# A reordered front, b2 on a later semaphore, and the float16 rounding of h2 on VectorE

## The diff under test

The DMA of b2 moves behind those of the first two experts' weights and to the semaphore ld_x3; o_wT's goes to ld_wk. In the front, s0 is computed ahead of the folds of the keys, the routing's transposes ahead of a tile, the scores ahead of the selected values, and the low parts of the values ahead of a tile; ScalarE and GpSimd follow with the context's parts. GpSimd's split of w0[1] waits for z1_ready and its low parts of wk wait for y_lo. In the loop, VectorE makes h2_hi (a copy with rounding to float16) right ahead of h2_lo, and ScalarE no longer does. The product with b2 moves from expert 1 to expert 3, and acc starts from xs[2] in the first accumulation.

```diff
@@ -263,12 +263,12 @@
             for j in range(4):
                 load(sp, f"ld_cT{j}", cT_nat[:, :, j * 512:(j + 1) * 512], ctxT[:, :, j * 512:(j + 1) * 512])
             load(sp, "ld_v1", v_wT, v_wT_in)
-            load(sp, "ld_v1", o_wT_nat, o_wT_in)
+            load(sp, "ld_wk", o_wT_nat, o_wT_in)
             load(sp, "ld_wk", wk_nat, Wkv[:, :, 0:1024])
             load(sp, "ld_wv1", wv_nat[:, :, 512:1024], Wkv[:, :, 1536:2048])
-            load(sp, "ld_v1", b2n[0:E2, :], b2)
             for e in range(2):
                 sp.dma_start(w0_nat[e % 2], w0[e]).then_inc(sem(f"w0_{e % 2}"), 16)
+            load(sp, "ld_x3", b2n[0:E2, :], b2)
             load(sp, "ld_x3", wq_sb[:], Wq)
             load(sp, "ld_x3", wide[:, W_NK:], wide_in[W_NK:].partition_broadcast(128))
             load(sp, "ld_x3", wout_sb[:], Wout)
@@ -354,11 +354,12 @@
                 ins.then_inc(sem("w0_split"), 1)
 
 
+            low_cT(2)
+            low_cT(3)
             split_w0(0)
-            low_cT(2)
+            pool.wait_ge(sem("z1_ready"), 1)
             split_w0(1)
-            low_cT(3)
-            pool.wait_ge(sem("y_ready"), 3)
+            pool.wait_ge(sem("y_lo"), 1)
             pool.wait_ge(sem("wk_hi"), 1)
             for t in range(CT):
                 for j in range(2):
@@ -494,19 +495,15 @@
                 last.then_inc(sem("mk_ps"), 1)
 
             turn_y(0)
-            pe.wait_ge(sem("ld_mk"), ndma["ld_mk"])
-            fold_k(0)
-            fold_k(1)
-
-
             pe.wait_ge(sem("s0_in"), 2)
             o = bank(4, 0, D)
             mm(o, r0T, w_inT, stop=False)
             mm(o, ones[0:1, 0:S], rows[0:1, R_BIN:R_BIN + D], start=False, stop=False)
             pe.wait_ge(sem("s0_in"), 3)
             mm(o, wt0, u0, start=False).then_inc(sem("s0_ps"), 1)
-            fold_k(2)
-            fold_k(3)
+            pe.wait_ge(sem("ld_mk"), ndma["ld_mk"])
+            for i in range(4):
+                fold_k(i)
 
 
             turn_y(1)
@@ -526,11 +523,11 @@
                 mm(bank(K1_BANKS[i + 1]), yT[:], v_wT[:, 4 * i:4 * i + 4, :].rearrange("p a b -> p (a b)"))\
                     .then_inc(sem("v_ps"), 1)
 
-            fill(1)
             pe.wait_ge(sem("w_ready"), 2)
             for j in range(3):
                 last = tr(ps[0:E1, 3, j * S:(j + 1) * S], sel[:, j, :])
             last.then_inc(sem("rT_ps"), 1)
+            fill(1)
             pe.wait_ge(sem("diag_ready"), 2)
             for i, part in enumerate((kn_hi, kn_lo)):
                 pe.wait_ge(sem("kn_lo"), 4)
@@ -542,6 +539,14 @@
             for s in range(K1):
                 last = mm(bank(5, 256 + s * S, S), rT_sb[0:E1, s * S:(s + 1) * S], rT_sb[0:E1, 2 * S:3 * S])
             last.then_inc(sem("g_ps"), 1)
+            pe.wait_ge(sem("qbd_ready"), 2)
+            pe.wait_ge(sem("kS_ready"), 1)
+            for s in range(K1):
+                for g in range(2):
+                    if (s, g) == (0, 1):
+                        pe.wait_ge(sem("v_lo"), 1)
+                    rh, rl = (q[:, 4 * g:4 * g + 4, :].rearrange("p a b -> p (a b)") for q in (qbd_hi, qbd_lo))
+                    mm3(bank(2 * s + g), kS_hi[:, s, :], kS_lo[:, s, :], rh, rl).then_inc(sem("sc1_ps"), 1)
             pe.wait_ge(sem("v_lo"), 2)
             pe.wait_ge(sem("g_ready"), 1)
             for s in range(K1):
@@ -549,12 +554,6 @@
                     last = mm(bank(5, s * 256, 256), diag[:, e, s, :], v_hl[:, e].rearrange("p a b -> p (a b)"),
                               start=(e == 0), stop=(e == E1 - 1))
             last.then_inc(sem("vS_ps"), 1)
-            pe.wait_ge(sem("qbd_ready"), 2)
-            pe.wait_ge(sem("kS_ready"), 1)
-            for s in range(K1):
-                for g in range(2):
-                    rh, rl = (q[:, 4 * g:4 * g + 4, :].rearrange("p a b -> p (a b)") for q in (qbd_hi, qbd_lo))
-                    mm3(bank(2 * s + g), kS_hi[:, s, :], kS_lo[:, s, :], rh, rl).then_inc(sem("sc1_ps"), 1)
             fill(2)
             pe.wait_ge(sem("vS_ready"), 1)
             for s in range(K1):
@@ -598,7 +597,7 @@
 
             def down0(e):
                 if e >= 2:
-                    pe.wait_ge(sem("acc0_ready"), e - 1)
+                    pe.wait_ge(sem("acc0_ready"), e - 1 if e != 3 else 3)
                 pe.wait_ge(sem("h2_ready"), e + 1)
                 for t in range(FT2):
                     w = slice(F2 + t * 128, F2 + (t + 1) * 128)
@@ -611,13 +610,15 @@
                 n_fill = fills_of(e) if e < E2 else 0
                 if e < E2:
                     up0(e)
-                if e == 1:
+                fill(n_fill - n_fill // 3)
+                if e == 2:
 
                     pe.wait_ge(sem("w_ready"), 3)
+                    pe.wait_ge(sem("acc0_ready"), 1)
                     tr(ps[0:E2, 2, 384:512], wgt[:]).then_inc(sem("rT_ps"), 1)
-                fill(n_fill - n_fill // 3)
-                if e == 1:
+                if e == 3:
                     pe.wait_ge(sem("rT_ready"), 2)
+                    pe.wait_ge(sem("ld_x3"), ndma["ld_x3"])
                     mm(bank(3, 128, D), rT_sb[0:E2, 0:S], b2n[0:E2, :]).then_inc(sem("b2_ps"), 1)
                 if e >= 1:
                     down0(e - 1)
@@ -1095,15 +1096,15 @@
             for e in range(E1):
                 ins = ts(diag[:, e, 0, :], bank(5, 384, 128), sel[:, 0, e:e + 1], ALU.mult)
             ins.then_inc(sem("diag_ready"), 1)
-            fill(1)
-            dve.wait_ge(sem("g_ps"), 1)
-            tt(gmask, bank(5, 256, 256).rearrange("p (s q) -> p s q", s=K1), bc(causal, 1, K1), ALU.mult)\
-                .then_inc(sem("g_ready"), 1)
             for i in range(2):
                 dve.wait_ge(sem("v_hi"), i + 1)
                 o = v_hl[:, 4 * i:4 * i + 4]
                 tt(o[:, :, 1, :], bank(K1_BANKS[i + 1]).rearrange("p (e d) -> p e d", e=4), o[:, :, 0, :], ALU.subtract)\
                     .then_inc(sem("v_lo"), 1)
+            fill(1)
+            dve.wait_ge(sem("g_ps"), 1)
+            tt(gmask, bank(5, 256, 256).rearrange("p (s q) -> p s q", s=K1), bc(causal, 1, K1), ALU.mult)\
+                .then_inc(sem("g_ready"), 1)
             fill(1)
             dve.wait_ge(sem("g_ready"), 1)
 
@@ -1155,23 +1156,29 @@
             acc = xs[0]
 
             def h2_low(e):
+                dve.wait_ge(sem("gelu_done"), FT2 * (e + 1))
+                if e >= 2:
+                    dve.wait_ge(sem("down0_ps"), e - 1)
+                dve.tensor_copy(h2_hi[e % 2], h2_32[e % 2]).then_inc(sem("h2_hi"), 1)
                 dve.wait_ge(sem("h2_hi"), e + 1)
                 tt(h2_lo[e % 2], h2_32[e % 2], h2_hi[e % 2], ALU.subtract).then_inc(sem("h2_ready"), 1)
 
             for e in range(E2 + 1):
-                if e == 1:
-                    dve.wait_ge(sem("rT_ps"), 2)
-                    dve.tensor_copy(rT_sb[0:E2, 0:S], ps[0:E2, 2, 384:512]).then_inc(sem("rT_ready"), 1)
-                    dve.wait_ge(sem("b2_ps"), 1)
-                    step(tt(acc[:], xs[2][:], bank(3, 128, D), ALU.add))
                 if e < E2:
                     h2_low(e)
+                if e == 3:
+                    dve.wait_ge(sem("b2_ps"), 1)
+                    dve.wait_ge(sem("acc0_ready"), 2)
+                    step(tt(acc[:], acc[:], bank(3, 128, D), ALU.add))
                 if e >= 1:
                     dve.wait_ge(sem("down0_ps"), e)
                     if e >= 2:
                         dve.wait_ge(sem("acc0_ready"), e - 1)
-                    stt(acc[:], bank(2 + (e - 1) % 2, 0, D), wgt[:, e - 1:e], acc[:], ALU.mult, ALU.add)\
-                        .then_inc(sem("acc0_ready"), 1)
+                    stt(acc[:], bank(2 + (e - 1) % 2, 0, D), wgt[:, e - 1:e], (acc if e >= 2 else xs[2])[:], ALU.mult,
+                        ALU.add).then_inc(sem("acc0_ready"), 1)
+                if e == 2:
+                    dve.wait_ge(sem("rT_ps"), 2)
+                    dve.tensor_copy(rT_sb[0:E2, 0:S], ps[0:E2, 2, 384:512]).then_inc(sem("rT_ready"), 1)
                 if e < E2:
                     fill(fills_of(e))
                 if e == 2:
@@ -1431,6 +1438,7 @@
             kn_high(1)
             k1_copy(3)
             kn_high(2)
+            cT_high(2)
             kn_high(3)
             act.wait_ge(sem("w_ready"), 1)
             for e in range(E1):
@@ -1438,30 +1446,33 @@
             ins.then_inc(sem("diag_ready"), 1)
             act.wait_ge(sem("rT_ps"), 1)
             copy(rT_sb[0:E1, :], ps[0:E1, 3, 0:3 * S]).then_inc(sem("rT_ready"), 1)
-            fill(1)
             for i in range(2):
                 act.wait_ge(sem("v_ps"), i + 1)
                 copy(v_hl[:, 4 * i:4 * i + 4, 0, :], bank(K1_BANKS[i + 1]).rearrange("p (e d) -> p e d", e=4))\
                     .then_inc(sem("v_hi"), 1)
+            fill(1)
             act.wait_ge(sem("kS_ps"), 1)
             copy(kS_hi, bank(0, 0, 256).rearrange("p (s q) -> p s q", s=K1))
```

(23 more changed lines are left out.)

## What the kernel has to compute

```python
x = x + L0_xattn(layernorm(x), ctx, ...)     # s0: a depooling scan plus a projection
x = x + L0_attn(layernorm(x), ...)           # 8 experts, top 2, linear attention over 8 heads
x = x + L0_ffn(layernorm(x), ...)            # 16 experts, top 4
x = x + L1_xattn(layernorm(x), ctx, ...)     # 16 heads over 2048 context rows
x = x + L1_attn(layernorm(x), ...)
x = x + L1_ffn(layernorm(x), ...)

# L0_ffn, dense over its experts here:
hidden = gelu(einsum('bld,efd->blef', x, w1) + b1, approximate=False)
exp_out = einsum('blef,edf->bled', hidden, w2) + b2
sel = take_along_axis(exp_out, topi[..., None], axis=2)
fused = sum(w[..., None] * sel, axis=2)
```

## Where the time went without the edit

| | |
|---|---|
| time, median of 3 runs | 310.94 us (309.61 to 320.31) |
| time of the profiled execution | 309.37 us |
| its span, slowest core | 307.5 us (cores: 302.9 to 307.5) |
| busy over the span | PE 262.0, DVE 232.8, ACT 212.0, POOL 138.8 us |

### One profiled run, no edit

The page is one execution under the profiler, slowest core; times in us unless marked ns, Lnnn a source line. Parts: engine busy times, 40 slices in busy tenths (PEclk is TensorE's granted clock), DMA queues, the critical chain, the costliest instruction groups (busy, mean ns, idle before and its releaser), DMA issues.

```text
span 307.5 us, 6036 instructions; the slowest of 8 cores (302.9 to 307.5 us)
## 1 busy us (share of the span) xinstructions
PE 262.0 (85%) x2290; PEld 175.9 (57%) x2290; DVE 232.8 (76%) x548; ACT 212.0 (69%) x441; POOL 138.8 (45%) x149
## 2 busy tenths in 40 slices
PE   3877779789969999899997879999999999967595
PEld 3753254344535554455555457778676777835495
DVE  3847149877789798988656889999898998574654
ACT  2066048349996999999755878998989899304342
POOL 2367408195983344535200036668657666600000
PEclk9989599899997999999999899999999999995589
DMA  6899710202322422230000050232123020000000
GB/s 125 224 275 242 299 68 4 67 0 78 129 69 70 124 83 69 68 119 19 2 0 3 0 206 11 94 104 65 40 106 102 9 98 0 2 0 2 0 3 6
DMA packets 7806, 22.97 MB, mean 75 GB/s; under 512 B 913, under 2 KB 2018, under 8 KB 7778
## 3 DMA queue, kind: packets, MB, share of 16 engines
q1 hardware_dynamic: 7778, 22.59, 24.1%
HBM read 22.56 MB, written 0.03 MB: 73 GB/s over the span
## 4 chain that ended last, share of the span: by engine, by line
PE 38%; ACT 27%; DVE 14%; SPq 6%; issue 5%; POOL 5%; DMA 4%; ACTq 0%; DVEq 0%; POOLq 0%
PE ps L410 32%; ACT arena L1343 16%; ACT arena L1509 6%; SPq L222 6%; PE ps L413 6%; DVE arena L825 5%; DMA b2n<-in_b 4%; ACT arena L1481 2%; DVE newton L830 2%; POOL arena L298 2%; DVE ps L825 1%; DVE unit_s L1214 1%; DVE x L833 1%; POOL arena L380 1%; POOL zat L298 1%
## 5 line engine op out<-in xcount | busy, mean ns | idle before, releaser
L410 PE MATMUL ps<-arena 128*128 128x512 f16 (+8 forms) x1200 | 147.6, 277 | 8.9 <-DVE arena L825 8.9
L1343 ACT ACTIVATE arena<-ps 128x512 f16<-128x512 f32 (+7 forms) x193 | 106.1, 571 | 39.6 <-PE ps L410 21.8
L410 PEld LDWEIGHTS ps<-arena 128*128 128x128 f16 (+3 forms) x1200 | 83.9, 104 | 58.1 <-DVE arena L825 13.8
L825 DVE TENSOR_TENSOR arena<-ps,arena 128x512 f16<-128x512 f32 (+3 forms) x155 | 101.7, 676 | 17.1 <-ACT arena L1343 15.4
L298 POOL TENSOR_TENSOR arena<-arena 128x512 f16<-128x512 f32 x56 | 65.1, 1175 | 24.9 <-ACT arena L1343 15.5
L298 POOL TENSOR_TENSOR arena<-wq_sb,arena 128x512 f16<-128x512 f32 x16 | 19.3, 1205 | 56.2 <-ACT wq_sb L1343 52.4
L1214 DVE TENSOR_REDUCE unit_s<-ps 128x1 f32<-128x512 f32 (+1 forms) x48 | 41.1, 865 | 0.9 <-PE ps L410 0.9
L413 PE MATMUL ps<-cst,arena 128*128 128x128 f32 x265 | 36.4, 280 | 2.5 <-ACT arena L1560 1.2
L413 PEld LDWEIGHTS ps<-cst,arena 128*128 128x128 f32 x265 | 31.4, 143 | 10.0 <-ACT arena L1560 1.4
L1509 ACT ACTIVATE arena<-ps,nmax 128x1024 f32<-128x1024 f32 x32 | 36.0, 1126 | 0.2 <-DVE nmax L830 0.2
L410 PE MATMUL ps<-arena,q_hh 128*128 128x512 f16 x64 | 24.7, 386 | 7.3 <-ACT arena L1509 7.2
(11 more groups left out here) (216 smaller groups left out, 281.2 us busy)
## 6 DMA issues: line engine op xcount, KB each, us to landing
arena<-in_w SPq DMA_DIRECT2D x16, 512.0 KB, 3.4
arena<-in_w SPq DMA_DIRECT2D x8, 768.0 KB, 4.6
arena<-in_ctxT SPq DMA_DIRECT2D x4, 512.0 KB, 12.2
arena<-in_Wkv SPq DMA_DIRECT2D x2, 512.0 KB, 12.1
arena<-in_Wkv SPq DMA_DIRECT2D x1, 1024.0 KB, 14.6
arena<-in_k_w SPq DMA_DIRECT2D x1, 512.0 KB, 8.9
arena<-in_v_wT SPq DMA_DIRECT2D x1, 512.0 KB, 9.5
wq_sb<-in_Wq SPq DMA_DIRECT2D x1, 512.0 KB, 9.5
```

What stands on the lines that cost most here:

```text
L410: return pe.matmul(o, lhsT, rhs, start=start, stop=stop, **k)
L825: return dve.tensor_tensor(o, a, b, op)
L1343: return act.activation(o, i, ACT.Copy, scale=scale)
```

## Measured

New time over old: 0.970, so faster.

| | before | after |
|---|---|---|
| time, median | 312.37 us (309.61 to 320.31, 4 runs) | 301.42 us (301.25 to 302.76, 4 runs) |
| ratio | | 0.970, 95% interval 0.965 to 0.975 |
| time of the profiled execution | 309.37 us | 301.28 us |
| span, slowest core (all cores) | 307.5 us (302.9 to 307.5) | 299.1 us (295.9 to 299.1) |
| busy PE, DVE, ACT, POOL | 262.0, 232.8, 212.0, 138.8 us | 255.2, 243.2, 203.2, 143.0 us |

The kernel became 3.0% faster; the ratio leaves out the runs of the kernel before that fell in a slower state, which its median includes.

A forecast was written before the change was run, and what follows sets the result against it. It took the front as bound by a chain through TensorE, ScalarE and VectorE, the expert loop by ScalarE, then TensorE in its last experts. 310 - 8 (front) + 0.5 (loop) gave about 302 us, range 298 to 307.

The forecast's parts named there:

- the front: Everything before the expert loop: all gains there summed to about -8 us.
- the loop: Loop over sixteen experts: the bound passes from ScalarE to VectorE, nearly nothing gained, -1 to +2 us, +0.5 in the sum.
- The main cause: Front, value products: TensorE idled 4.30 us for the 8 KB of b2 on a shared semaphore; all 4.3 us go away.
- The wait's price: Front, value products: 4.3 us of idle time, plus about 1 us for the clock that sagged to 0.84 behind it.
- s0 ahead of the folds: Start of the front: s0 first, together with scores ahead of the selected values, should give 1 to 2 us.
- The order of the middle: Middle of the front: scores ahead of the selected values, together with s0 ahead of the folds, should give 1 to 2 us.
- GpSimd out of VectorE's way: Front: GpSimd slows VectorE's serial chains; with its pieces waiting for them to end, about 1.5 us comes back.
- the strongest way to the other side: Loop: VectorE's copy collides with GpSimd, 1.5 us per expert in all sixteen, 14 us lost, 316 us; slower by over 2%: 0.05.
- The rest: After the loop over the experts: nothing changes.

## Looking back

### Why the prediction was right in its time, and which of its steps missed

The forecast was 302 us in a range of 298 to 307; 301.42 us was measured. That it came so close is luck: the front gave 10.1 us where 8 were said, the loop took 2.2 where 0.5 was said, and the two errors nearly cancelled.

- **The main cause was called.** TensorE had idled 1.4 to 4.8 us by core (4.3 in the slowest) at the value products for an 8 KB transfer (b2) that is needed only some 40 us later, but shared a semaphore with the value weights and stood behind 1.6 MB of other transfers. With b2 moved alone, and nothing else, the spans of cores at high clock fell from 304.9 to 299.45 us; the whole change took the median core of its pair of runs from 305.25 to 297.40. With b2 put back alone in the changed kernel, the time rose from 312.49 to 317.44 us, on a chip where both had a clock of 0.86.
- **The wait's price was set a little low.** It was put at 4.3 us and 1 us for the clock. b2 alone brought the end of y_lo from 63.53 to 57.63 us, 5.9. The clock's part is 2.8 us in the slowest core: after the idle time the granted clock was 0.50 (1.2 GHz) for five us, and the value products and the tile behind them took 3.78 + 2.43 us instead of 1.96 + 1.46. The Trainium skill ("TensorE: Matmul & The Clock Gate", "What's actually happening") says that the array's default state is throttled and that activity releases it; the trace agrees.
- **s0 ahead of the folds: the step missed.** Computing s0 before the keys are folded was said to give part of 1 to 2 us. x plus s0 did come 1.0 us earlier, but the transpose of the next y now stands behind all four folds, which ran for the most part at a clock of 0.50, and yT came 1.0 us later. Putting the old start back in the changed kernel gained nothing either: in six of eight cores the clock then fell to 0.50 under the key products, which took 5.3 us instead of 3.60, and the value products began at the same 29.5 us. The low clock only moves from one stretch to the other. What comes first in a list matters less than whether TensorE stands still.
- **The order of the middle gave its share.** It was the other part of those 1 to 2 us. With b2 moved alone, the stretch from the value products to o's reduction took 16.37 us, and 17.96 in two cores where the clock fell; with the whole change it took 14.53 in all eight cores, so 1.8 to 3.4 us less. Which engine's order gives it is open: with TensorE's own put back, at a clock of 0.81, only 0.6 us were lost.
- **GpSimd out of VectorE's way: right in sum, not in its parts.** It was said that 1.5 us come back when GpSimd's pieces wait for VectorE's chains. The norm over the heads gave 1.3 us in the median core, 4.31 us becoming 2.98: before, GpSimd was busy beside it in every core, after, in none. y_lo's slow form had hit three cores of eight, so the median got nothing from it; the slowest core did (0.9 us), and it had lost 1.2 us more to a clock of 0.50 in the same stretch. The Trainium skill ("SBUF — State Buffer", "SBUF: two separate sides") says that GpSimd and VectorE lock a shared pair of ports for a whole instruction, whichever starts first; VectorE when it runs in a two-port mode or, against a GpSimd instruction that reads SBUF, when it has two SBUF inputs. The trace agrees in part: y_lo, with two SBUF inputs, took 1.10 to 1.20 us beside GpSimd's subtractions in three cores, yet 0.29 beside them in the other five, and 0.29 in all eight after the change. With the two new waits taken out of the changed kernel, y_lo took 1.05 us in all eight cores, but the kernel, at a clock of 0.81, lost 0.1 us. What cleared the norm was not tested alone; GpSimd's new order of pieces and the wait for z1 are the candidates.
- **The loop: mis-sized.** It was put at -1 to +2 us, +0.5 in the sum, with a copy of 0.35 to 0.65 us. It measured +2.2. That the bound passes from ScalarE to VectorE was right: the chain through the loop was 48% ScalarE's copies before and 55% VectorE's subtractions after. The copy itself was cheap, 0.43 us, and an undisturbed turn of VectorE is 5.83 us, the same as ScalarE's 5.85. The collision with GpSimd was named as the strongest way to the other side, at 1.5 us in each of 16 experts, but the sum held nothing for it. It came, smaller and in fewer turns: where GpSimd starts its piece of the next weights just before h2's low part, that takes 0.98 us instead of 0.69, and the turn 6.12. Between 85 and 155 us none of a core's 12 or 13 low parts took over 0.85 us before; after, 4 of 11 or 12 did in seven cores and 7 in the slowest; at 0.29 us each that makes, as an estimate, 1.2 to 2.0 us. The rounding alone on VectorE, in the kernel before, lengthened the stretch by 1.6 us and the kernel by 0.6% (0.1 to 1.1%). The other 0.6 us are lost by expert 2: from the end of y_lo to its wait for GpSimd's null-key product the whole change took 23.12 us, before 22.22, with the rounding alone 22.50. GpSimd's later start on wk, which now waits for y_lo, explains a part at most: with that wait and the one for z1 taken out, at a clock of 0.81, the null-key product came 0.3 us earlier (23.62 us instead of 23.93). The rest stays open.
- **The rest was unchanged, as said.** From the copy of yT behind the experts to the end of the span 139.70 us before, 139.62 after.

What stays open: the 4 us of the front's 10 that did not come from b2 lie in the norm over the heads (1.3 to 1.5 us) and between the value products and o's reduction (1.8 us or more), but no run splits the second by engine at full clock. And giving the rounding back to ScalarE in the changed kernel should bring 1.6 to 2.2 us at full clock, an estimate from the 1.6 it cost alone and the 2.2 the loop lost; it was measured only at 0.81, where it brought 0.7 and 0.8.

One limit of the result was not foreseen at all. On the two chips of the experiments the gain did not show against undisturbed runs of the kernel before, for the changed kernel ran there at a clock of 0.86 and the kernel before mostly did not. On the first, the three runs of the kernel before with all eight cores at 0.93 or more took 308.43, 309.61 and 312.71 us, and the changed kernel's four took 311.89 to 313.11; it beat only those runs in which some cores of the kernel before had fallen too (316 to 334 us). On the second, the changed kernel with TensorE's old middle order was 0.5% slower than the kernel before (0.2 to 0.9%). The 3.0% come from runs in which the clock was granted; whether a chip grants it decides more here than the change does.

### What to carry to other kernels

Look for the first long idle time of TensorE and ask which byte it ended on: a semaphore shared by several transfers waits for the last of them, however small, and the low clock behind the idle time adds to the bill (2.8 us to 4.3 in the slowest core here). Moving an operation off the busiest engine pays only down to the next engine's turn: add up both turns from the rows, and put on top what a neighbour on shared ports will add once the two start together. Read a stretch over all cores before sizing a term; a slow step in the slowest core was absent in five others. And read the granted clock of every run before comparing two kernels: on two chips here the kernel with less idle time was granted less.

### What the runs showed of the hardware that was not expected

On the first chip of the experiments every core of the changed kernel had a clock of 0.86 over the span in all four runs, and 0.81 from 29 to 31 us on in all eight cores of the trace, while the kernel before kept 0.93 or more in 36 of 48 core executions of the same series. With b2 moved alone in the kernel before, 16 of 40 kept it. Table by stretch of the changed kernel on that chip, core 0:

```profile
28.00:30.00 2.00, 1.50 (x7) 0.49 (x5) 2.00 (x10) 2.00 (x6) 2.00 (x3) 1.00 1.04 311
30.00:31.00 1.00, 0.57 (x2) 0.31 (x3) 0.88 (x4) 1.00 (x5) 1.00 (x2) 0.96 1.23 307
31.00:32.00 1.00, 1.00 (x3) 0.44 (x2) 1.00 (x5) 1.00 (x5) 1.00 (x2) 0.81 0.90 273
...
200.00:205.00 5.00, 4.62 (x55) 3.59 (x54) 4.57 (x11) 4.46 (x9) 4.20 (x6) 1.00 0.02 5
```

0.81 is neither 1.2 nor 2.4 GHz. The Trainium skill ("TensorE: Matmul & The Clock Gate", "Seeing it yourself") tells of a current limiter that takes a whole die to 13/16 once three of its cores run dense matmuls. 13/16 is 0.81, so the level agrees. The whole die does not: in a run of the kernel before on that chip cores 4 and 5 had 0.857 over the span, and cores 6 and 7 of the same die 0.939 and 0.944. In the trace of the changed kernel with TensorE's old start, cores 2 and 3 ran at 0.81 from 95 to 245 us and cores 0 and 1 beside them did not; the measurement decides. The median core's loop grew from 104.3 to 110.3 us, and the span from 297.4 to 309.3. On the second chip 76 of 80 core executions of the changed kernel with TensorE's old middle order had 0.87 or less, and 15 of 152 of the kernel before were under 0.93. In the pair's four runs of the changed kernel no core was under 0.94. Why is not shown.
